# Three of four norms of a self-attention output moved into the attention loop, with the reciprocal root on GpSimd, and the feed-forward bias rows prepared during the key projection

## The diff under test

The statistics and the aggregation of batches 0, 1 and 2 move into steps 8, 12 and 16 of VectorE's loop, and their scaling to `tok` into steps 11, 15 and 19. Their reciprocal roots move to POOL, ahead of the products of units 6, 10 and 14, as the same eight dependent steps, each followed by a wait on a semaphore. The norm of batch 3 stays behind the loop on VectorE. The bias rows get a buffer of their own, are loaded after the key weight, rounded on ACT right after the query parts are stored, and stacked on VectorE after the third tile of the keys.

```diff
--- before.py
+++ after.py
@@ -210,12 +210,9 @@
         aTlo = sb("aTlo", [P, KD, D], F32R, st2)
         tok = sb("tok", [P, B, D], F32, st2)
         g32 = sb("g32", [P, KD, D], F32, st2)
-        st0 = ExitStack()
-        fb_raw = sb("fb_raw", [2, NF, D], F32, st0)
-        st0.close()
+        fb_raw = sb("fb_raw", [2, NF, D], F32, st2)
         fb_st = sb("fb_st", [P, NF, D], F32R, st2)
         ones2 = sb("ones2", [P, P], F32R, st2)
-        fb_hi = raw[0:2].rearrange("p a k o -> p (a k) o")[:, 0:NF].bitcast(F32R)
         st3 = ExitStack()
         qz2 = sb("qz2", [P, KD, 4, D], F32, st3)
         kT2 = sb("kT2", [P, KD, D], F32, st3)
@@ -281,6 +278,7 @@
                                     sem("self_pv"), sem("self_out"))
         u_sum = sem("self_out_summed")
         s_pre = sem("vector_steps")
+        n_st, n_step = sem("attn_out_statistics"), sem("rstd_steps_on_pool")
         s_ones2, s_h = sem("self_v_ones"), sem("h_ready")
         w_in = [sem("ffn_chunk_loaded0"), sem("ffn_chunk_loaded1")]
         w_out = [sem("ffn_chunk_stored0"), sem("ffn_chunk_stored1")]
@@ -432,19 +430,18 @@
                     sp.wait_ge(kv_mm, NTILE * NI)
                     load_raw(0)
                     load_raw(1)
-            for n in (WK, WV, WAO):
-                load_raw(n)
+            load_raw(WK)
+            sp.wait_ge(s_fbz, 1)
+            sp.dma_start(fb_raw[:].rearrange("p f d -> p (f d)"),
+                         f_bias.rearrange("f d -> (f d)").partition_broadcast(2)).then_inc(s_fb, 16)
+            load_raw(WV)
+            load_raw(WAO)
 
             for f in range(NF):
 
                 sp.wait_ge(s_lin, FFREE[f])
                 for w, into in enumerate((Whi, Wlo)):
                     sp.dma_start(into[:, FSLOT[f]].bitcast(F32), wview(w_dram[f, w])).then_inc(s_fw[FSLOT[f]], 16)
-                if f == 2:
-
-                    sp.wait_ge(s_fbz, 1)
-                    sp.dma_start(fb_raw[:].rearrange("p f d -> p (f d)"),
-                                 f_bias.rearrange("f d -> (f d)").partition_broadcast(2)).then_inc(s_fb, 16)
             out_v = out.rearrange("(b p) d -> p b d", p=P)
             for b in range(B):
                 sp.wait_ge(s_fin, b + 1)
@@ -581,8 +578,28 @@
                 nc.gpsimd.tensor_tensor(vh2[:, b, :, 2 * HD:3 * HD],
                                         vrest2[:, b % 2].rearrange("p (h c) -> p h c", c=HD),
                                         vh2[:, b, :, HD:2 * HD], ALU.subtract).then_inc(s_v3, 1)
+            def rstd_step(ins):
+                rstd_steps[0] += 1
+                ins.then_inc(n_step, 1)
+                pool.wait_ge(n_step, rstd_steps[0])
+
+            rstd_steps = [0]
+
+            def attention_out_rstd(b):
+
+                c = slice(b, b + 1)
+                pool.wait_ge(n_st, 2 * (b + 1))
+                rstd_step(nc.gpsimd.tensor_scalar(nh[:, c], mv[:, b, 1:2], LN_EPS, -0.5, ALU.add, ALU.mult))
+                rstd_step(nc.gpsimd.tensor_scalar(rs[:, c].bitcast(I32), nh[:, c].bitcast(I32), -0.5, RGUESS,
+                                                  ALU.mult, ALU.add))
+                for _ in range(3):
+                    rstd_step(nc.gpsimd.tensor_scalar(rt[:, c], rs[:, c], rs[:, c], nh[:, c], ALU.mult, ALU.mult))
+                    rstd_step(nc.gpsimd.tensor_scalar(rs[:, c], rt[:, c], 1.5, rs[:, c], ALU.add, ALU.mult))
+
             for u in range(NU):
 
+                if u >= 6 and u % 4 == 2:
+                    attention_out_rstd(u // 4 - 1)
                 pool.wait_ge(u_sum, 2 * (u + 1))
                 nc.gpsimd.tensor_tensor(o_tok[:, u // 4, P * (u % 4):P * (u % 4) + P].rearrange("p (h c) -> p h c", c=HD),
                                         osum2[:, u % 2], rc2[:, u % 2].unsqueeze(2).broadcast_to([P, 4, HD]),
@@ -968,6 +985,9 @@
                 for j in range(4):
                     ins = nc.scalar.activation(qz2[:, m, j], ps[:, 4 + m], ACT.Copy, scale=rowmask[:, j:j + 1])
                 ins.then_inc(s_q2, 1)
+            act.wait_ge(s_fb, 16)
+            act.wait_ge(s_fbz, 1)
+            nc.scalar.copy(fb_st[0:2], fb_raw[:]).then_inc(s_fbh, 1)
             for b in range(B + 1):
                 if b < B:
                     act.wait_ge(s_lin, 12 + b + 1)
@@ -992,10 +1012,6 @@
                     ins = nc.scalar.activation(g32[:, k, P * b:P * b + P], bank_view(b)[:, k], ACT.Identity,
                                                scale=g_a[:, k:k + 1], bias=be_a[:, k:k + 1])
                 ins.then_inc(s_g, 1)
-                if b == 1:
-                    act.wait_ge(s_fb, 16)
-                    act.wait_ge(s_Wlo, 5)
-                    nc.scalar.copy(fb_hi, fb_raw[:]).then_inc(s_fbh, 1)
 
             nc.scalar.activation(gelu_tab[:], gelu_tab[:], ACT.Gelu)
             for blk in range(NBLK):
@@ -1265,6 +1281,10 @@
                 nc.vector.tensor_scalar(kT2[:, m], ps[:, 4 + m], SCALE, None, ALU.mult).then_inc(s_k2, 1)
                 if m == 0:
                     weight_hi(WAO)
+                if m == 2:
+                    dve.wait_ge(s_fbh, 1)
+                    nc.vector.scalar_tensor_tensor(out=fb_st[0:2], in0=fb_st[0:2].bitcast(F32), scalar=is_low[0:2, 2:3],
+                                                   in1=fb_raw[:], op0=ALU.mult, op1=ALU.add).then_inc(s_fbs, 1)
 
             for b in range(B):
                 dve.wait_ge(s_v1, b + 1)
@@ -1302,18 +1322,25 @@
                     nc.vector.reciprocal(rc2[:, u % 2], acc[:, :, 3 * HD]).then_inc(u_sum, 1)
                     nc.vector.tensor_reduce(osum2[:, u % 2], acc[:, :, 0:3 * HD].rearrange("p h (s c) -> p h c s", s=3),
                                             AX.X, ALU.add).then_inc(u_sum, 1)
+                if n in (8, 12, 16):
+                    b = n // 4 - 2
+                    dve.wait_ge(u_o, 4 * (b + 1))
+                    nc.vector.bn_stats(stats[:, b], o_tok[:, b]).then_inc(n_st, 1)
+                    dve.wait_ge(n_st, 2 * b + 1)
+                    nc.vector.bn_aggr(mv[:, b], stats[:, b]).then_inc(n_st, 1)
+                if n in (11, 15, 19):
+                    b = (n + 1) // 4 - 3
+                    dve.wait_ge(n_step, 8 * (b + 1))
+                    nc.vector.tensor_scalar(tok[:, b], o_tok[:, b], mv[:, b, 0:1], rs[:, b:b + 1],
+                                            ALU.subtract, ALU.mult).then_inc(s_tok, 1)
 
             norm = Norm(steps, lambda b: o_tok[:, b], tok, s_tok)
-            for b in range(B):
-                dve.wait_ge(u_o, 4 * (b + 1))
-                norm.stats(b)
-                norm.finish((b,))
+            dve.wait_ge(u_o, 4 * B)
+            norm.stats(B - 1)
+            norm.finish((B - 1,))
             norm = Norm(steps, lambda b: x_sb[:, b], h_tok, s_h)
             both_parts(steps, 0, 0)
             both_parts(steps, 1, 0)
-            dve.wait_ge(s_fbh, 1)
-            nc.vector.scalar_tensor_tensor(out=fb_st[0:2], in0=fb_hi.bitcast(F32), scalar=is_low[0:2, 2:3],
-                                           in1=fb_raw[:], op0=ALU.mult, op1=ALU.add).then_inc(s_fbs, 1)
             token_stage(steps, lambda b: both_parts(steps, b, 0), residual_tile(16), norm,
                         ahead=lambda b: low_tile(b, 8))
             for blk in range(NBLK):
```

## What the kernel has to compute

```python
def _L0_attn_ref(x, Wq, Wk, Wv, Wo, gamma, beta):
    ...
    qkv = jnp.einsum('bsdh,bhts->bthd', vh, attn)
    qkv = qkv.reshape(B, S, E)
    mu = jnp.mean(qkv, axis=-1, keepdims=True)
    var = jnp.mean(jnp.square(qkv - mu), axis=-1, keepdims=True)
    ln = (qkv - mu) * jax.lax.rsqrt(var + LN_EPS) * gamma + beta
    return ln @ Wo.T

def _qlora_linear(x, q, scale, bias, la, lb):
    w = _dequant(q, scale)
    base = jnp.einsum('btd,od->bto', x, w) + bias
    lora = jnp.einsum('btr,or->bto', jnp.einsum('btd,rd->btr', x, la), lb)
    return base + lora

x = x + _L0_xattn_ref(_layernorm(x, axis=-1), ctx_1024, ctx_1024, mask_1x1xSxS2_ik0, ...)
x = x + _L0_attn_ref(_layernorm(x, axis=-1), ...)
x = x + _L0_ffn_ref(_layernorm(x, axis=-1), ...)
```

## The kernel as it stood

| | before |
|---|---|
| median of 3 runs | 993.36 us (984.5 to 997.08) |
| the profiled execution's own time | 991.23 us |
| its span in the trace | 989.5 us |
| busy: PE, DVE, ACT, POOL | 858.9 (87%), 688.1 (70%), 529.6 (54%), 426.7 (43%) us |
| self-attention loop on DVE | about 818.7 to 857.4 us |
| four norms of the attention output on DVE | 857.3 to 871.2 us |
| in one norm: statistics 128x512, aggregation | 0.69 us, 0.18 us |
| the reciprocal root's eight steps on one column | 858.23 to 860.24 us |
| granted PE clock from 857 to 872 us, and its level | 0.50, 1.2 GHz |
| output projection of the first batch on PE | 872.29 to about 876.7 us |

### One profiled run, no edit

The page is one execution under the profiler, slowest core; times in us unless marked ns, Lnnn a source line. Parts: engine busy times, 40 slices in busy tenths (PEclk is TensorE's granted clock), DMA queues, the critical chain, the costliest instruction groups (busy, mean ns, idle before and its releaser), DMA issues.

```text
span 989.5 us, 18127 instructions
## 1 busy us (share of the span) xinstructions
PE 858.9 (87%) x6736; PEld 733.8 (74%) x6736; DVE 688.1 (70%) x1443; ACT 529.6 (54%) x889; POOL 426.7 (43%) x373
## 2 busy tenths in 40 slices
PE   2889888998999889899999998999987698567997
PEld 1787777887788778778888877888766487446775
DVE  7553565776767757687667777676896528988676
ACT  2464646565575647557566664756774237431322
POOL 5544555657565534575575774332233122100020
PEclk9999899999999989999999999999999799789999
DMA  9768766967778554667858658652841042004201
GB/s 274 201 225 257 209 174 197 230 176 211 202 200 239 158 144 118 187 174 210 242 154 242 180 153 240 174 158 59 213 132 43 1 171 87 1 6 165 86 1 43
DMA packets 81995, 156.70 MB, mean 158 GB/s; under 512 B 13042, under 2 KB 21234, under 8 KB 81778
## 3 DMA queue, kind: packets, MB, share of 16 engines
q1 hardware_dynamic: 81908, 155.55, 55.0%
HBM read 83.15 MB, written 22.02 MB: 106 GB/s over the span
## 4 chain that ended last, share of the span: by engine, by line
PE 50%; DVE 17%; DMA 9%; POOL 9%; SPq 6%; issue 5%; ACT 3%; ACTq 0%; DVEq 0%; POOLq 0%
PE ps L683 7%; POOL clo L497 5%; DMA craw<-in_ctxT 5%; PE ps L656 4%; PE ps L657 4%; PE ps L658 4%; PE ps L671 4%; PE ps L648 3%; PE ps L646 3%; PE ps L647 3%; PE ps L701 3%; DMA x_sb<-lora_scratch 2%; SPq L365 2%; DVE ptlo L1137 2%; DVE rt L1054 2%
## 5 line engine op out<-in xcount | busy, mean ns | idle before, releaser
L908 ACT CAST pthi<-ps 128x512 f16<-128x512 f32 x256 | 149.9, 587 | 234.3 <-PE ps L683 234.2
L497 POOL TENSOR_TENSOR clo<-craw,chi 128x512 fp32r<-128x512 f32 x128 | 168.4, 1344 | 127.2 <-DVE chi L1036 70.2
L683 PE MATMUL ps<-ident,sm 128*128 128x128 f32 x1024 | 162.2, 282 | 44.3 <-DVE ptlo L1137 43.8
L1137 DVE TENSOR_TENSOR ptlo<-ps,pthi 128x512 f16<-128x512 f32 x256 | 173.6, 682 | 27.4 <-ACT pthi L908 27.0
L683 PEld LDWEIGHTS ps<-ident,sm 128*128 128x128 f32 x1024 | 119.1, 143 | 67.8 <-DVE ptlo L1137 32.4
L656 PE MATMUL ps<-whi,chi 128*128 128x256 f32 x512 | 158.4, 309 | 8.1 <-DVE rest L1112 3.9
L902 ACT ACTIVATE sm<-sm,nb 128x1024 f32<-128x1024 f32 x128 | 147.9, 1156 | 0.2
L657 PE MATMUL ps<-whi,clo 128*128 128x256 f32 x512 | 147.8, 289 | 0.0
L658 PE MATMUL ps<-wlo,chi 128*128 128x256 f32 x512 | 147.6, 288 | 0.0
L646 PE MATMUL ps<-chi,whi 128*128 128x512 f32 x256 | 110.8, 433 | 5.2 <-issue 3.6
L656 PEld LDWEIGHTS ps<-whi,chi 128*128 128x128 f32 x512 | 100.9, 197 | 11.0 <-POOL clo L497 4.5
(11 more groups left out here) (161 smaller groups left out, 1850.4 us busy)
## 6 DMA issues: line engine op xcount, KB each, us to landing
kst<-kparts SPq DMA_DIRECT2D x384, 128.0 KB, 3.6
craw<-in_ctxT SPq DMA_DIRECT2D x128, 256.0 KB, 5.1
lora_scratch<-x_sb SPq DMA_DIRECT2D x24, 256.0 KB, 3.2
x_sb<-in_fqT SPq DMA_DIRECT2D x24, 256.0 KB, 3.1
x_sb<-in_fsT SPq DMA_DIRECT2D x24, 256.0 KB, 3.5
x_sb<-lora_scratch SPq DMA_DIRECT2D x24, 256.0 KB, 4.9
w_scratch<-f_hi SPq DMA_DIRECT2D x24, 256.0 KB, 2.3
w_scratch<-x_sb SPq DMA_DIRECT2D x24, 256.0 KB, 3.0
```

The costliest lines, as they stand in the source:

```text
L497: nc.gpsimd.tensor_tensor(clo[:, g % 2, k], craw[:, g % 2, k], chi[:, g % 2, k].bitcast(F32), ALU.subtract).then_inc(s_c_lo, 1)
L683: mm = nc.tensor.transpose(ps[:, 4 + n % TB, ksl(y)], sm[:, h % 2, ksl(4 * t + y)], ident[:])
L908: nc.scalar.copy(pthi[:, n % PTR], ps[:, 4 + n % TB].rearrange("p (y q) -> p y q", y=4)).then_inc(pt_hi, 1)
L1137: nc.vector.tensor_tensor(ptlo[:, n % PTR], ps[:, 4 + n % TB].rearrange("p (y q) -> p y q", y=4), pthi[:, n % PTR], ALU.subtract).then_inc ...
```

## A guess before measuring

VectorE was taken to bound the self-attention loop and the norms behind it. Three norms (10.4 us) leave, 4.3 us return, the third root pays extra: gain 3.8 us; 993.4 - 3.8 and a little less gives 989 us, range 981 to 996.

## Timing with the edit

The kernel now needs 0.68% less time.

The changed kernel takes 987.54 us (median of 12 runs, 982.66 to 994.36) against 996.46 us for the kernel before beside it (median of 12 runs, 984.5 to 1005.32). The ratio is 0.9932, 95% interval 0.9906 to 0.9958: faster by 0.7%, within 2%. A second comparison of the same two kernels gave 0.9964 (0.9935 to 0.9992). Every ratio here is estimated from the runs within 1.5% of the fastest of their kernel, so it isn't the quotient of the medians. Forecast was 989 us.

The account below looks back on a forecast made before the run.

Parts of the forecast that it names:

- DVE is the bound of the loop, so what is moved there is paid: Self-attention loop: VectorE sets the pace, busy 9.78 of 10 us, so norm work put there has no slack.
- The price in the loop: Self-attention loop: three times statistics, aggregation and scaling, about 1.45 us together with gaps, add 4.3 us on VectorE.
- The third batch's root on the path: Loop end: on POOL it can't start before unit 13's product, takes 2.8 us; fourth norm ends near 867.3, not 871.18.
- POOL is fast enough for the first two: Roots on POOL in the loop: a chained step takes 0.35 us, a root 2.8 us, against some 5 us of loop time.
- The way to a slower kernel that was named: Loop roots: at 0.9 us per POOL step a root takes 7.2 us, VectorE stalls twice, the kernel ends near 998 us.
- The bias work is worth nothing: Output and key projections: its 3.40 us on VectorE hid behind the first projection tile and hides in the key projection too.
- The clock before the projection: Before the output projection: TensorE's granted clock stands at 0.50; a shorter gap may return a microsecond, not counted on.

## Review

### Why the prediction was right

**The main cause.** The change is faster because DVE, which ends the chain in this stage, norms one batch behind the self-attention loop instead of four, while the eight dependent steps of the reciprocal root of the other three are made by POOL. Measured from the first masking of the loop, the first product of the output projection comes after 48.98 us instead of 53.63, 4.65 us earlier, and the first residual addition 4.1 to 4.3 us earlier in two traces. With the norms moved and the bias rows left as they were, the two stretches are 49.01 and 53.99 us and the whole kernel's ratio to the one before is 0.9957 (0.9926 to 0.9988), 4.3 us of 995. The whole change gave 0.9932 (0.9906 to 0.9958) and, compared again, 0.9964 (0.9935 to 0.9992). The stage's 4.1 to 4.6 us, 0.41 to 0.47% of the time, lie at the edge of the first interval and well inside the second; what the first ratio shows beyond them is not tied to anything in the change.

**DVE is the bound of the loop, so what is moved there is paid.** Right in the main. In the loop it was busy 9.78 of 10 us before and 9.80 after. With the roots also on DVE in the loop, the first product came at 55.31 us in the one trace of that kernel, 1.2 us of them idle time of DVE at a lower granted clock of PE; about 54.1 us without it is still no earlier than the 53.63 us before the change. The first and the third of those norms each lengthened the loop by 3.45 us, as much as a norm takes behind it. So a whole norm on DVE in this loop costs what it saves, and the gain is there because POOL takes the roots. The whole times of that kernel, 0.9973 (0.9934 to 1.0013), are too scattered to show this.

**The price in the loop was the term that was mis-sized.** The forecast put the statistics and scalings of three batches in the loop at 4.3 us, 3.8 of it up to the last sum. Measured: from the first masking to the last sum of the loop it was 40.88 us after and 38.20 us before, 2.68 us more. One reason is the reading of durations: an instruction's successor on DVE starts some 0.1 us before its end. From start to next start statistics and aggregation take 0.82 to 0.86 us and a scaling 0.46, where the forecast counted 0.90 and 0.55; that is 0.3 us. Of the other 0.8 us, 0.46 fell into a wait that the loop had anyway: the second batch's scaling shortened DVE's wait for the rounded weights from 0.69 to 0.23 us. The last 0.3 us aren't assigned. The wait, first before and then after the change:

```profile
853.41 0.69 DVE L1294 TENSOR_TENSOR ptlo<-ps,pthi 128x512 f16<-128x512 f32 x1 [0.69 <-ACT pthi L983]
```

```profile
846.01 0.54 DVE L1334 TENSOR_SCALAR tok<-o_tok,mv,rs 128x512 f32<-128x512 f32 x1
846.77 0.69 DVE L1314 TENSOR_TENSOR ptlo<-ps,pthi 128x512 f16<-128x512 f32 x1 [0.23 <-ACT pthi L1003]
```

The loop cost 1.1 us less than forecast and the time between its end and the last norm was 3.0 us instead of 2.7, so the stage gained 4.65 us where 3.8 were forecast.

**The third batch's root on the path.** Right in kind and size: 2.8 us were forecast for the eight steps on POOL, 2.90 measured, and DVE waited 1.90 us for the end of them and 0.29 us for POOL's products behind them. What the prediction didn't draw from it is that moving this batch is worth nothing. With only two batches moved the first product came at 48.56 us, 0.4 us earlier than with three; with three moved and the third root put one product earlier on POOL it came at 48.31 us.

**POOL is fast enough for the first two.** Right. Each of the two roots ended about 0.9 us before DVE's scaling: the first at 834.99 us in the trace after, its scaling started at 835.89. The way to a slower kernel that was named, a step of 0.9 us, didn't come about; a step took 0.36 us.

**The bias work is worth nothing.** Right. With the bias rows prepared early and all four norms left behind the loop the ratio was 0.9995 (0.9963 to 1.0027), with 53.73 us from the first masking to the first product and 58.34 us to the residual addition, against 53.63 and 58.26. The stacking, 3.40 us on DVE, hid behind PE's first projection tile, with 0.65 us to spare where the norms were moved and the stacking wasn't, and it hides in the key projection now: from the first key tile's copy to the loop's first masking it is 20.27 us before and after. Behind the projection tile it hides, by an estimate, only as long as that tile runs largely at 1.2 GHz: the tile took about 5 us, while twelve products at the 0.23 us from start to start seen at 2.4 GHz would take 2.8, and the stacking ended 4.3 us after the tile's first product. No run shows the tile at full clock.

**The clock before the projection.** The prediction allowed for a microsecond given back by the shorter gap, and didn't count on it. It gave nothing: the granted clock was 0.50 there before and after, although the time from the last product of the loop's units on PE to the first of the projection fell from 15.6 to 8.2 us. It took a little back instead: from the first product to the first residual addition it is 5.2 and 5.0 us after the change against 4.6 before, which is why the 4.65 us at the first product are 4.1 to 4.3 us at the addition. The Trainium skill, TensorE: Matmul & The Clock Gate, says in the section on what is actually happening that the engine's default state is throttled and activity releases the throttle; the traces agree, with 0.50 through the norms, where PE does little, and 1.00 later in the projection, where it is busy without a gap.

**The time itself.** 989 us were forecast, 987.54 measured, and part of that closeness is luck, since the medians of the same kernel before were 993.36, 996.46, 995.05 and 992.68 us from one comparison to the next. The range of 981 to 996 us would have held a change worth nothing too; what bears the forecast out is the stage, 4.65 us against 3.8.

### What to carry to other kernels

Before moving a serial step into a loop, ask who bounds the loop: the step must fall apart into a short part for the bound engine and a dependent chain for one that idles, and the last batches of a pipelined loop gain little, as their chain has little later work to hide behind (moving the third of four cost 0.4 us here). Compare traces by stretches from a common event inside the stage; runs of the same kernel of a thousand microseconds differ by more than such a change gives, from 984.5 to 1005.32 us for the one before. Place the chain in the other engine's order by when its inputs are ready, and look at which buffer the work behind it must free.

### What the runs showed of the hardware

After an identical idle time of 3.16 us in the same program, PE ran a tile at a granted clock near 0.52 in one execution and at 1.00 in another: 6.13 against 3.43 us for one tile. Over the stretch of some 113 us behind the first residual addition, eight traces fell into three lengths, 112.5 us (four of them), 116.6 (two) and 118.1 to 118.3 (two); the changed kernel itself showed the first two of them, so the edits don't decide between these. The Trainium skill, TensorE: Matmul & The Clock Gate, says in the section on what is actually happening that the activity monitor runs on freely and doesn't restart with the kernel; that fits the two tiles, which don't prove it.

On one column of 128 partitions a chained `tensor_scalar` took 0.19 us with constants and 0.26 and 0.34 us with one and two per-partition operands on POOL, against 0.15, 0.21 and 0.27 us on DVE. A root of eight steps took 2.90 us on POOL and 2.02 us on DVE, 1.4 times as long, where a subtraction of 128x512 elements took 1.34 us on POOL and 0.69 on DVE, 1.9 times as long.
